# Reordering the graph half: exponentials around v's ReLU, rectified y one step later, xl's transposes in the bank of prob's

## What was changed

On ScalarE the exponentials of group s - 1 are split: three graphs before v's ReLU, the fourth behind it. The ReLU of y of group s - 3 stands behind the copy of xnT in step s; it was that of group s - 2, between k's ReLU and v's. The last two groups keep the old place. On TensorE xl's transposes move from behind prob's to between k and y, and write bank p in place of bank t. The copy of xlT into SBUF moves to the end of ScalarE's step while projections run. VectorE's order follows, with the aggregation of the statistics and the inverse sums later in a step. The matmuls that only keep TensorE busy write bank v (the last hunk of the diff, cut here, has three more of them).

```diff
@@ -86,7 +86,8 @@
     def ln_columns(s):
         return 0 if live(s + 2) else G, 2 * G if live(s - 3) else G
 
-    GUESSES = sum(chained(s) for s in range(-3, GROUPS + 5))
+
+    LATE = GROUPS - 2
 
     bias2_dram = nc.dram_tensor("bias2_scratch", (GRAPHS, D), F32).ap()
 
@@ -474,15 +475,17 @@
                 nc.scalar.activation(dst[:, :], src[:, :], ACT.Relu,
                                      bias=bias_cols[:, n:n + 1]).then_inc(ready, 1)
 
-            def exponentials(g, par):
-                act.wait_ge(max_ready, g + 1)
-                wait(act, probT_in_psum, g)
-                wait(act, rden_ready, g - 1)
-                for j in range(G):
+            def exponentials(g, par, graphs=range(G)):
+                if 0 in graphs:
+                    act.wait_ge(max_ready, g + 1)
+                    wait(act, probT_in_psum, g)
+                    wait(act, rden_ready, g - 1)
+                for j in graphs:
                     last = nc.scalar.activation(
                         prob[:, j * P:(j + 1) * P], score[:, j * P:(j + 1) * P], ACT.Exp,
                         scale=-1.0, bias=neg_max[:, par, j:j + 1], accum_out=den[:, par, j:j + 1])
-                last.then_inc(prob_ready, 1)
+                if G - 1 in graphs:
+                    last.then_inc(prob_ready, 1)
 
             def relu_y(g, par):
                 act.wait_ge(y_in_psum, g + 1)
@@ -495,7 +498,8 @@
 
             def keep_xlT(g):
                 act.wait_ge(xlT_in_psum, g + 1)
-                nc.scalar.activation(group(xlT_res, g), b_t[:, :],
+                nc.scalar.activation(group(xlT_res, g),
+                                     (b_t if is_last(g, GROUPS) else b_p)[:, :],
                                      ACT.Copy).then_inc(xlT_ready, 1)
 
             def step(i, c):
@@ -505,14 +509,16 @@
                     act.wait_ge(xnT_in_psum, g + 1)
                     wait(act, v_in_psum, g)
                     nc.scalar.activation(xnT[:, :], b_t[:, :], ACT.Copy).then_inc(xnT_ready, 1)
+                if live(s - 3) and s - 3 < LATE:
+                    relu_y(s - 3, (s - 3) % 2)
                 g = s - 2
                 if live(g):
                     act.wait_ge(probT_in_psum, g + 1)
                     wait(act, y_in_psum, g)
                     nc.scalar.activation(probT[:, :], b_p[:, :], ACT.Copy).then_inc(probT_ready, 1)
                 if is_last(s - 2, GROUPS):
-                    relu_y(s - 2, c % 2)
-                elif live(s - 4):
+                    relu_y(s - 2, s % 2)
+                elif live(s - 4) and not live(s):
                     keep_xlT(s - 4)
                 if is_last(s - 1, GROUPS):
                     exponentials(s - 1, (c + 1) % 2)
@@ -526,17 +532,21 @@
                 if live(g):
                     act.wait_ge(k_in_psum, g + 1)
                     relu_of(kT, b_k, 1, k_ready)
+                if live(s - 1) and not is_last(s - 1, GROUPS):
+                    exponentials(s - 1, (c + 1) % 2, range(G - 1))
                 if is_last(s - 2, GROUPS):
                     keep_xlT(s - 4)
-                elif live(s - 2):
-                    relu_y(s - 2, c % 2)
+                elif live(s - 2) and s - 2 >= LATE:
+                    relu_y(s - 2, s % 2)
                 g = s
                 if live(g):
                     act.wait_ge(v_in_psum, g + 1)
                     wait(act, vw_in_psum, g)
                     relu_of(vT, b_v, 2, v_ready)
                 if live(s - 1) and not is_last(s - 1, GROUPS):
-                    exponentials(s - 1, (c + 1) % 2)
+                    exponentials(s - 1, (c + 1) % 2, range(G - 1, G))
+                if live(s) and live(s - 4):
+                    keep_xlT(s - 4)
 
             run_steps(act, step, -2, 6, 12, GROUPS + 3)
 
@@ -647,13 +657,22 @@
                             ALU.add, ALU.min, neg_max[:, g % 2, j:j + 1])
                     op.then_inc(max_ready, 1)
 
-                def graph_layer_out(g):
+                def inverse_sums(g):
+                    wait(dve, rel_ready, g - 1)
+                    dve.wait_ge(prob_ready, g + 1)
+                    nc.vector.reciprocal(rden[:, g % 2, :], den[:, g % 2, :]
+                                         ).then_inc(rden_ready, 1)
+
+                def layer_out(g):
                     dve.wait_ge(rel_ready, g + 1)
                     nc.vector.tensor_tensor(group(x_res, g), group(x_res, g), b_y[:, :],
                                             ALU.add).then_inc(x1_ready, 1)
+
+                def out_stats(g):
                     dve.wait_ge(x1_ready, g + 1)
                     for j in range(G):
-                        op = nc.vector.bn_stats(stats[:, odd, G + j, :], graph(x_res, g * G + j))
+                        op = nc.vector.bn_stats(stats[:, (g + 1) % 2, G + j, :],
+                                                graph(x_res, g * G + j))
                     op.then_inc(stats2_done, 1)
 
                 draining = isinstance(s, int) and s >= GROUPS
@@ -666,12 +685,25 @@
                     nc.vector.tensor_tensor(b_s[:, :], b_s[:, :], adj_sb[:, odd, :],
                                             ALU.mult).then_inc(scores_masked, 1)
                     row_max(g)
+                early_out = live(s - 3) and s - 3 < LATE
+                if early_out:
+                    layer_out(s - 3)
+                if live(g):
                     wait(dve, y_in_psum, g - 1)
                     if isinstance(g, int) and g == 0:
                         dve.wait_ge(wo_in, 16 * 2)
                     dve.wait_ge(vw_in_psum, g + 1)
                     nc.vector.tensor_tensor(by_graph(vw[:, odd, :]), by_graph(b_w[:, :]),
                                             repeat(bo_bc[:, :], G), ALU.add).then_inc(vw_ready, 1)
+                if early_out:
+                    dve.wait_ge(ln_mv_ready, s + 2)
+                    out_stats(s - 3)
+                if s >= 0 and live(s + 3):
+                    dve.wait_ge(ln_mv_ready, s + 2)
+                if live(s + 3):
+                    dve.wait_ge(x_in[odd], 16 * (i + (c + 3) // 2 + 1))
+                if s >= 0:
+                    x_stats(range(G))
                 if live(s + 2):
                     dve.wait_ge(stats1_done, s + 3)
                     wait(dve, xn_ready, s + 1)
@@ -679,23 +711,18 @@
                     dve.wait_ge(stats2_done, s - 2)
                 if chained(s):
                     wait(dve, xl_ready, s - 4)
-                if live(s + 3):
-                    dve.wait_ge(x_in[odd], 16 * (i + (c + 3) // 2 + 1))
-                g = s - 2
-                if live(g):
-                    wait(dve, rel_ready, g - 1)
-                    dve.wait_ge(prob_ready, g + 1)
-                    nc.vector.reciprocal(rden[:, par, :], den[:, par, :]).then_inc(rden_ready, 1)
-                if chained(s):
                     for j in range(lo, hi):
                         op = nc.vector.bn_aggr(mv[:, par, j, :], stats[:, par, j, :])
                     op.then_inc(ln_mv_ready, 1)
-                g = s - 1
-                x_stats(range(G))
+                if s < 0:
+                    x_stats(range(G))
                 if not draining or is_last(s - 2, GROUPS):
                     mean_sums(s - 5)
+                if live(s - 1):
+                    inverse_sums(s - 1)
                 if is_last(s - 2, GROUPS):
-                    graph_layer_out(s - 2)
+                    layer_out(s - 2)
+                    out_stats(s - 2)
                 if is_last(s - 3, GROUPS):
                     g = s - 3
                     dve.wait_ge(ln_ready, s + 3)
@@ -709,8 +736,9 @@
                     op.then_inc(last_xl_ready, 1)
                 if draining and not is_last(s - 2, GROUPS):
                     mean_sums(s - 5)
-                if live(s - 2) and not is_last(s - 2, GROUPS):
-                    graph_layer_out(s - 2)
+                if live(s - 2) and s - 2 >= LATE and not is_last(s - 2, GROUPS):
+                    layer_out(s - 2)
+                    out_stats(s - 2)
 
             run_steps(dve, step, -3, 6, 12, GROUPS + 5)
 
@@ -921,7 +949,7 @@
                 g = s
                 if live(g):
                     pe.wait_ge(xn_ready, g + 1)
-                    wait(pe, xlT_ready, g - 4)
+                    wait(pe, xnT_ready, g)
                     transposes(b_t, xn[:, c % 2, :], xnT_in_psum)
                 g = s - 1
                 if live(g):
@@ -939,18 +967,14 @@
                     keep_busy(b_q, 3)
                 if live(g):
                     pe.wait_ge(prob_ready, g + 1)
-                    wait(pe, probT_ready, g)
+                    wait(pe, xlT_ready, g - 2)
                     transposes(b_p, prob, probT_in_psum)
+
                 def transpose_xl(g):
                     pe.wait_ge(xl_ready, g + 1)
-                    if live(s):
-                        wait(pe, xnT_ready, s + 1)
-                    else:
```

(19 more changed lines are left out.)

## The program it belongs to

```python
# x (64, 128, 128), adj (64, 128, 128) of 0 and 1
def gnn(x, mask):                       # called with layernorm(x)
    v = relu(x @ Wv + bv); q = relu(x @ Wq + bq); k = relu(x @ Wk + bk)
    scores = einsum('bnh,bmh->bnm', q, k)
    att = softmax(scores * mask - 9e15 * (1 - mask), axis=2)
    return relu(einsum('bnm,bmh->bnh', att, v) @ Wo + bo)
def ffn(x):                             # called with layernorm(x)
    # the mean over a graph's nodes chooses 2 of 8 experts for the graph
    h = gelu(x @ W1[e] + b1[e]); y = h @ W2[e] + b2[e]
    return layer_norm(sum of the 2 weighted y + x, gamma, beta)
x = x + gnn(layernorm(x), adj)
x = x + ffn(layernorm(x))
```

## The kernel as it stood

| what | value |
|---|---|
| median of 3 runs | 270.11 us (269.83 to 270.11) |
| the profiled execution: time | 271.76 us |
| its span | 270.0 us |
| TensorE (PE) busy | 250.2 us, 93% |
| VectorE (DVE) busy | 204.7 us, 76% |
| ScalarE (ACT) busy | 178.4 us, 66% |
| GpSimd (POOL) busy | 173.4 us, 64% |
| mean granted TensorE clock | 0.963 |

### Profiler output for the unedited kernel

One profiled execution on the slowest core, in us unless ns is written; L12 is line 12 of the kernel. 1 busy time (PEld: TensorE's weight loads), 2 busy tenths in 40 slices (PEclk: granted clock), 3 DMA queues, 4 the chain that ended last, 5 costly groups with the idle time before them and its releaser, 6 DMA issues.

```text
span 270.0 us, 6674 instructions
## 1 busy us (share of the span) xinstructions
PE 250.2 (93%) x1774; PEld 214.6 (80%) x1774; DVE 204.7 (76%) x883; ACT 178.4 (66%) x556; POOL 173.4 (64%) x312
## 2 busy tenths in 40 slices
PE   8699999999999999998869999999999999999980
PEld 6267766677667777767738999999999999999980
DVE  2346767888777776666661299999999999999995
ACT  1258888888888898887161666666666666666640
POOL 6877598888888898545501156666666666666653
PEclk9899999999999999999965899999999999999997
DMA  6732325242432211391103666677677767777112
GB/s 193 192 92 68 114 78 156 80 151 84 130 105 81 72 62 66 90 316 60 65 30 111 212 212 210 217 240 245 206 232 239 233 220 224 228 227 238 50 41 79
DMA packets 50331, 40.15 MB, mean 149 GB/s; under 512 B 3691, under 2 KB 45766, under 8 KB 50294
## 3 DMA queue, kind: packets, MB, share of 16 engines
q1 hardware_dynamic: 48000, 35.77, 41.9%
q10 hardware_dynamic: 2198, 3.75, 5.6%
q0 software_dynamic: 96, 0.20, 0.2%
HBM read 14.90 MB, written 4.23 MB: 71 GB/s over the span
## 4 chain that ended last, share of the span: by engine, by line
PE 68%; ACT 16%; issue 6%; DVE 4%; POOL 3%; DMA 1%; POOLq 0%; ACTq 0%; DVEq 0%
ACT prob L482 10%; PE bank_q L1041 6%; PE bank_k L1041 6%; PE bank_p L1041 6%; PE bank_k L960 5%; PE bank_v L1052 5%; PE bank_q L960 5%; PE bank_w L1052 5%; PE bank_y L1041 5%; PE bank_y L914 5%; PE bank_s L1052 5%; PE bank_t L1052 5%; ACT bank_y L491 4%; PE bank_p L906 4%; PE bank_t L906 3%
## 5 line engine op out<-in xcount | busy, mean ns | idle before, releaser
L834 DVE SCALAR_TENSOR_TENSOR x_res<-xl_res,rstd,x_res 128x128 f32<-128x128 f32 x64 | 35.8, 594 | 1.0 <-POOL rstd L442 0.8
L439 POOL TENSOR_SCALAR z_var<-mv 128x2 f32<-128x2 f32 (+1 forms) x33 | 6.5, 198 | 43.0 <-DVE mv L819 43.0
L652 DVE TENSOR_TENSOR x_res<-x_res,bank_y 128x512 f32<-128x512 f32 x16 | 11.0, 687 | 24.5 <-ACT bank_y L491 24.5
L377 POOL TENSOR_SCALAR xn<-x_res,neg_mean,rstd 128x128 f32<-128x128 f32 x64 | 28.0, 456 | 0.5
L394 POOL TENSOR_TENSOR rstd<-ln_var,neg_half 128x8 f32<-128x8 f32 (+1 forms) x21 | 28.4, 1350 | 0.0
L431 POOL TENSOR_TENSOR x_res<-x_res,beta_bc 128x512 f32<-128x512 f32 x16 | 21.6, 1351 | 9.6 <-DVE w_bc L779 9.6
L377 POOL TENSOR_SCALAR xl<-x_res,neg_mean,rstd 128x128 f32<-128x128 f32 x60 | 26.3, 453 | 1.6
L577 ACT ACTIVATE hT<-bank_k,w_pick 128x128 f32<-128x128 f32 x64 | 18.3, 369 | 13.1 <-PE bank_k L1041 13.1
L427 POOL TENSOR_TENSOR xl_res<-xl_res,b2bc 128x512 f32<-128x512 f32 x15 | 20.3, 1354 | 9.2 <-DMA b2bc<-bias_scratch 9.2
L577 ACT ACTIVATE hT<-bank_q,w_pick 128x128 f32<-128x128 f32 x64 | 18.3, 369 | 11.9 <-PE bank_q L1041 11.9
L577 ACT ACTIVATE hT<-bank_y,w_pick 128x128 f32<-128x128 f32 x64 | 18.3, 369 | 10.5 <-PE bank_y L1041 10.5
(11 more groups left out here) (126 smaller groups left out, 699.2 us busy)
## 6 DMA issues: line engine op xcount, KB each, us to landing
w_pick<-w_sb SPq DMA_DIRECT2D x124, 129.0 KB, 2.5
x_res<-in_x SPq DMA_DIRECT2D x16, 256.0 KB, 3.3
adj_sb<-in_adj SPq DMA_DIRECT2D x16, 256.0 KB, 3.0
xl_res<-xl SPq DMA_DIRECT2D x16, 256.0 KB, 2.3
out<-x_res SPq DMA_DIRECT2D x15, 256.0 KB, 3.9
b2bc<-bias_scratch ACTq DMA_DIRECT2D x14, 256.0 KB, 3.6
w_sb<-in_L_ffn_W SPq DMA_DIRECT2D x1, 1024.0 KB, 6.1
b2bc<-bias_scratch SPq DMA_DIRECT2D x1, 256.0 KB, 3.6
```

Source lines behind the costliest of these rows:

```text
L377: op = nc.gpsimd.tensor_scalar(dst[:, j * D:(j + 1) * D], graph(x_res, g * G + j), neg_mean[:, par, at:at + 1], rstd[:, par, at:at + 1], A ...
L834: vec.scalar_tensor_tensor(graph(x_res, b), graph(xl_res, b), rstd[:, b // G % 2, b % G:b % G + 1], graph(x_res, b), ALU.mult, ALU.add).th ...
```

## Expected

The prediction took a graph-half loop that TensorE nearly fills, 7.15 us a step, as the bound. Saving 0.25 us in about 14 steps, 3.5 us, less the drain's loss, net 2.8 us, gave 267.3 us, range 266.2 to 269.2.

## Measured

Run time went down by 2.6%.

The changed kernel takes 263.23 us (median of 4 runs, 262.49 to 263.64) against 270.11 us: the ratio is 0.9739, with a 95% interval of 0.9717 to 0.9761, or 6.9 us less. The prediction was 267.3 us with a range of 266.2 to 269.2: the direction was right, the gain two and a half times as large as forecast.

The account below looks back on a forecast made before the run.

Parts of the forecast that it names:

- TensorE no longer waits: Graph half: with three exponentials ahead of v's ReLU, TensorE's 0.24 us idle before prob's transposes in each step ends.
- A step becomes its own work, about 6.90 us: Graph half: one step for four graphs falls from 7.15 us to TensorE's own work, about 6.90 us.
- The longer loop over two steps fits with little to spare: Graph half: new loop from y's ReLU through xl and v to the copies, about 13.6 us against 13.8 of TensorE's work.
- The drain gives 0.7 us back: End of the graph half: y's ReLU ahead of probT's copy makes group 15's exponentials start an estimated 0.7 us later.
- The strongest way to the other side: Graph half: late VectorE or GpSimd links make the two-step loop 14.5 us, a step 7.25, kernel 272.2; chance of slower 0.08.

## Afterwards

### Why the gain was larger than forecast

**The main cause.** In the old order TensorE waited in every step for prob, whose four exponentials (1.66 us) ran behind v's ReLU, and that behind y's. Ending that wait took the step from 7.15 to 6.57 us, 6.13 us over the eleven steps from the fourth to the fifteenth; the medians fell from 270.11 to 263.23 us. With the old order kept and only two of four exponentials run per group, TensorE's work unchanged, the step was 6.58 us: the same step, by shortening on ScalarE alone what TensorE waited for. (That kernel took 262.67 us; 1.00 us of its gain lies in a shorter end of the graph half, which the change did not bring.)

**"TensorE no longer waits": right for prob.** The wait on prob was named as what keeps the step open, and it is gone from the chain of waits. With all four exponentials put back behind v's ReLU the step was 7.02 us. In two steps TensorE waited for xl instead (below).

**"A step becomes its own work, about 6.90 us": wrong, and the step that failed.** The floor was read from TensorE's busy time in one step. The true one is 6.57 us. A stall adds to busy time: eight small matmuls that are followed at once take 0.89 us from start to start, but stand as 1.06 us busy when nothing follows, and the transposes behind the wait took 0.58 us to the next start instead of 0.44. So the wait cost 0.40 + 0.15 + 0.03 = 0.58 us, of which the profile marked 0.24 idle. The prediction had 0.25 us a step in its place, and 3.5 us for all steps; they gave 6.81. The old trace held the answer: xn's transposes there started at 75.40 us and the scores at 75.84, 0.44 us for what stood as 0.60 busy. The Trainium skill, in Perfetto Trace Analysis, section Identifying the Most-Contended Engine, says that matmul busy share is a bad measure of how near TensorE is to its limit, because its matmuls are pipelined, and to use the share of peak arithmetic and the busy share of the weight loads instead. This case's traces agree on the first: matmuls were busy 97% of the old step (6.91 of 7.15 us), which left room for 3%, and the step fell by 8%. The weight loads' busy time stayed, 5.10 and 5.04 us, and their share rose from 71% to 77%; it moved the right way, but 71% gave no floor either.

**"The longer loop over two steps fits with little to spare": right in most steps, its length too long.** The loop (ReLU of y, statistics, xl, its transposes, y, v, the copies and round again) was put at 13.6 us against 13.8. Two steps took 13.14, which a loop of 13.6 would not have fitted. In most steps it did not bind: xl was done at 74.44 us (its normalisation started at 72.70 and took 1.74), the first weight load for its transposes started at 74.49 and the matmuls at 74.71. Prob's transposes start 0.11 us after their first load, so the spare is an estimated 0.1 us. In two steps TensorE did wait for xl: it came to the transposes 1.09 and 1.01 us after k's projection instead of 0.86, as soon as xl was done, and the steps took 6.86 and 6.78 us, together 0.5 us. With xl's transposes put back behind prob's, 1.72 us earlier in the step, TensorE's weight loads waited up to 1.6 us for xl and its matmuls up to 1.3, the step was 7.23 us and the kernel took 271.55 us.

**"The drain gives 0.7 us back": right in kind, too large.** The drain is what is left of the graph half after v's last projection. From there to the last group's exponentials it took 122.58 - 117.42 = 5.16 us before and 114.28 - 108.89 = 5.39 after: 0.23 us later and not 0.7. The link that was named is there: xl's transposes started 0.09 us after the end of probT's copy. But the ReLU of y ahead of this copy mostly filled time in which ScalarE had stood idle, 0.75 us before, and the copy came 3.51 us after v's projection instead of 4.19. To the router's matmul it was 17.36 and 17.49: 0.13 us lost. The other 0.10 came back where the aggregation of the last group but one no longer has the inverse sums ahead of it: it started 2.75 us after its y's ReLU instead of 2.85.

**The strongest way to the other side** was a loop over two steps of 14.5 us, through late links of VectorE or GpSimd. It did not come. It is what happens without one of the three moves: with xl's transposes back in their old place two steps took 14.5 us and the kernel 271.55. Without the others other waits come: with the ReLU of y back in its old step v's ReLU waited behind it (268.69 us), and with the exponentials back TensorE waited for both prob and xl (271.32 us). All three moves together took 263.23 us, none 270.21.

**What stays open.** The routing took 0.36 us less after. The difference is one wait, of VectorE for a matmul of eight columns that started 0.74 us ahead before and 0.38 after. From this matmul to TensorE's next one of the routing it was 2.42 us before and 2.41 with two exponentials left out of the old order, but 2.06 after and 2.06 to 2.07 in the three kernels with one move put back. So no single one of the three moves is needed for it. All four changed kernels share the new bank of the matmuls that only keep TensorE busy, which run right behind this matmul; that this is the cause was not tried by itself. Why xl came late in two steps of the changed kernel was not followed up either. The second half is the same within 0.14 us.

### What to carry to other kernels

Take TensorE's floor from the distances between starts where it runs without a wait in the same trace, and not from its busy time: here a wait hid more in the busy time (0.34 us) than it showed as idle (0.24). When one engine's order is changed to end a wait, follow what becomes late by it to its next use: here the split exponentials needed the late y, and the late y needed the later place of xl's transposes. A cheap way to price a wait is to leave out part of what it waits for and keep everything else.

### What the runs showed that was not expected

A wait of 0.24 us in the idle column of the matmuls cost 0.58 us of the step. The idle time of the weight loads said more: 0.43 us where the distance from v times Wo to prob's transposes was 0.40 longer, and 0.28 where it was 0.25 longer (all four exponentials behind v's ReLU again). It is no sure sign: in the changed kernel the loads for xl's transposes stood idle 0.45 us for xl, and the distance from k's projection was 0.86 as ever.

With all four exponentials put back behind v's ReLU, the two intervals behind the wait were 0.49 and 0.95 us instead of 0.43 and 0.86, so the slower pace reaches past the operation that waited. And the clock in the first 16 us differs between executions: from 9 to 16 us it was 0.76 in the trace of before and 1.00 in the five others. It goes with the 1.72 us by which v of step 1 was later, near the 1.65 us by which that execution stands above its median.
